# Second attention of a two-layer routed network: feature sums moved ahead, router steps moved and two conversions dropped

## The diff under test

The two feature sums follow `feature(1)` directly; the router's `indices` part comes behind them, its last part behind the product of the sums. The indices are compared as integers without a conversion to float, and the positions are reduced directly into integers, by a maximum in place of a sum (all but one of the 16 terms are zero), so that two DVE instructions per pair of tiles are gone in each router. The scaled `eb` factors of the sigmoid have two buffers in place of one. Waits are renumbered.

```diff
-        eb = sb("eb", [P, 4, NH])
+        eb = sb("eb", [P, 2, 4, NH])
-        PICK, RANK, GATE = 10, 4, 4
+        PICK, RANK, GATE = 9, 4, 3
-            def as_float(t, h, g, k):
+            def one_hot(t, h, g, k):
                 dve.wait_ge(r["picked"], k + 5)
-                dve.tensor_scalar(r["tf"][:, h, :, :], r["ti"][:, h, :, 0:2], 1.0, None, ALU.mult
-                                  ).then_inc(r["picked"], 1)
+                dve.tensor_tensor(r["hot"][:, h, :, :, :],
+                                  expert_id[:, :].unsqueeze(1).unsqueeze(1).to_broadcast([P, 2, TOPK, E]),
+                                  r["ti"][:, h, :, 0:TOPK].unsqueeze(3).to_broadcast([P, 2, TOPK, E]),
+                                  ALU.is_equal).then_inc(r["picked"], 1)
...
             def summed(t, h, g, k):
+                if r["layer"] == 1 and t >= 4:
+                    dve.wait_ge(r["sent"][h], 16 * (t - 1 - 2 * h))
                 dve.wait_ge(r["placed"], k + 3)
-                dve.reduce_sum(r["pf"][:, h, :], r["sel"][:, h, :, :, :].rearrange("p i k e -> p (i k) e"),
-                               AX_X).then_inc(r["placed"], 1)
+                dve.reduce_max(r["at"][:, g if r["layer"] == 0 else h, :],
+                               r["sel"][:, h, :, :, :].rearrange("p i k e -> p (i k) e"), AX_X).then_inc(r["placed"], 1)
...
             def stored(t, h, g, k):
-                if r["layer"] == 1 and t >= 4:
-                    dve.wait_ge(r["sent"][h], 16 * (t - 1 - 2 * h))
-                dve.wait_ge(r["placed"], k + 4)
-                dve.tensor_scalar(r["at"][:, g if r["layer"] == 0 else h, :], r["pf"][:, h, :], 1.0, None, ALU.mult
-                                  ).then_inc(r["gated"], 1)
...
# send0 (POOL)
+                pool.wait_ge(router0["placed"], RANK * (g + 1))
# send1 (POOL)
-                    pool.wait_ge(router1["gated"], GATE * g + 3)
+                    pool.wait_ge(router1["placed"], RANK * (g + 1))
# beta_parts (ACT); eb[:, ...] becomes eb[:, b % 2, ...] throughout
-                after(act, d_sum, DS * (t - 1) + 5)
+                after(act, d_sum, DS * (t - 2) + 5)
# first attention's loop (DVE)
-                (6, places[1]), (5, picks[2]), (3, moments2), (5, picks[3]), (6, places[2]), (0, masked),
-                (5, picks[4]), (6, places[3]), (2, inverse), (5, picks[5]), (0, negated), (2, add_attended),
+                (6, places[1]), (5, picks[2]), (3, moments2), (6, places[2]), (0, masked),
+                (5, picks[3]), (6, places[3]), (2, inverse), (5, picks[4]), (0, negated), (2, add_attended),
# second attention's loop (DVE)
-                (3, feature(1)), (8, places[3]), (7, picks[2]), (3, feature_sums), (7, picks[3]), (3, sums_product),
+                (3, feature(1)), (3, feature_sums), (7, picks[2]), (3, sums_product), (8, places[3]),
                 (6, norm5), (3, sigmoid_product), (3, sigmoid_inverse), (0, measure3), (3, sigmoid), (4, measure4),
-                (7, picks[4]), (3, qk_reduced), (4, moments4), (7, picks[5]), (3, coefficient), (1, scale3),
+                (7, picks[3]), (3, qk_reduced), (4, moments4), (7, picks[4]), (3, coefficient), (1, scale3),
```

More of the change, by code:

```diff
@@ L289, in router @@
                 "ti": sb(n + "ti", [P, 2, 2, 8], U32),
-                "tf": sb(n + "tf", [P, 2, 2, 2]),
                 "hot": sb(n + "hot", [P, 2, 2, 2, E]),
@@ L297, in router @@
                 "sel": sb(n + "sel", [P, 2, 2, 2, E]),
-                "pf": sb(n + "pf", [P, 2, 4]),
                 "at": sb(n + "at", [P, NT // 2 if layer == 0 else 2, 4], I32),
@@ L357, in indices, with both @@
                                   top[:, :, 0:1].to_broadcast([P, 2, 2]), ALU.subtract).then_inc(r["picked"], 1)
-            def as_float(t, h, g, k):
+            def one_hot(t, h, g, k):
                 dve.wait_ge(r["picked"], k + 5)
-                dve.tensor_scalar(r["tf"][:, h, :, :], r["ti"][:, h, :, 0:2], 1.0, None, ALU.mult
-                                  ).then_inc(r["picked"], 1)
-            def one_hot(t, h, g, k):
-                dve.wait_ge(r["picked"], k + 8)
[L366 to L372, removed]
+                dve.tensor_tensor(r["hot"][:, h, :, :, :],
+                                  expert_id[:, :].unsqueeze(1).unsqueeze(1).to_broadcast([P, 2, TOPK, E]),
+                                  r["ti"][:, h, :, 0:TOPK].unsqueeze(3).to_broadcast([P, 2, TOPK, E]),
+                                  ALU.is_equal).then_inc(r["picked"], 1)
+            def both(t, h, g, k):
+                dve.wait_ge(r["picked"], k + 8)
                 after(dve, r["rank"], g - 1)
@@ L375, in both @@
                                   ALU.add).then_inc(r["picked"], 1)
-            return [of_group(part, PICK) for part in (add_bias, largest, indices, as_float, one_hot, both)]
+            return [of_group(part, PICK) for part in (add_bias, largest, indices, one_hot, both)]
         def of_group(part, steps):
@@ L901, in beta_parts @@
                 act.wait_ge(d_b, t + 1)
-                act.activation(eb[:, 0, :], beta, ACT.Relu, scale=-1.0).then_inc(d_eb, 1)
-                act.activation(eb[:, 1, :], beta, ACT.Abs).then_inc(d_eb, 1)
+                act.activation(eb[:, b % 2, 0, :], beta, ACT.Relu, scale=-1.0).then_inc(d_eb, 1)
+                act.activation(eb[:, b % 2, 1, :], beta, ACT.Abs).then_inc(d_eb, 1)
                 act.wait_ge(d_eb, 3 * t + 2)
-                after(act, d_sum, DS * (t - 1) + 5)
-                act.activation(eb[:, 2:4, :], eb[:, 0:2, :], ACT.Exp, scale=-1.0).then_inc(d_eb, 1)
+                after(act, d_sum, DS * (t - 2) + 5)
+                act.activation(eb[:, b % 2, 2:4, :], eb[:, b % 2, 0:2, :], ACT.Exp, scale=-1.0).then_inc(d_eb, 1)
             def values_turned(t, b, q):
@@ L1219, in sigmoid_product @@
                 dve.wait_ge(d_sum, DS * t + 2)
-                dve.scalar_tensor_tensor(sums[:, 2, :], eb[:, 3, :], 1.0, sums[:, 1, :], ALU.add, ALU.mult
+                dve.scalar_tensor_tensor(sums[:, 2, :], eb[:, b % 2, 3, :], 1.0, sums[:, 1, :], ALU.add, ALU.mult
                                          ).then_inc(d_sum, 1)
@@ L1228, in sigmoid @@
                 dve.wait_ge(d_sum, DS * t + 4)
-                dve.tensor_tensor(sums[:, 4, :], sums[:, 3, :], eb[:, 2, :], ALU.mult).then_inc(d_sum, 1)
+                dve.tensor_tensor(sums[:, 4, :], sums[:, 3, :], eb[:, b % 2, 2, :], ALU.mult).then_inc(d_sum, 1)
             def qk_reduced(t, b, q):
```

## What the kernel has to compute

```python
# second attention: one step from a zero state for 16 heads of 64
q = elu(q) + 1; k = elu(k) + 1
q = q / sum(q); k = k / sum(k)             # the kernel: the two feature sums
v_ins = sigmoid(beta) * v
out = (v_ins (x) k) @ q                    # = sigmoid(beta) * (q . k) * v
# router, both layers
scores = softmax(x @ Wr + br)              # 16 experts
top_vals, top_idx = top_k(scores, 2)       # then only these two experts are applied
```

## Where the time went without the edit

| | before |
|---|---|
| median of 3 runs | 563.19 us (563.03 to 563.72) |
| the profiled execution: its own time, its span | 561.84 us, 560.1 us |
| granted TensorE clock, mean | 0.915 |
| busy: PE, DVE, ACT, POOL | 446.0, 378.8, 263.3, 250.5 us |
| the chain that ended last: PE, DVE, issue | 48%, 32%, 9% of the span |
| steps of L361 and L440 (the conversions) in that chain, one pair of tiles | 0.07 and 0.08 us |

### One profiled run, no edit

The page is one execution under the profiler, slowest core; times in us unless marked ns, Lnnn a source line. Parts: engine busy times, 40 slices in busy tenths (PEclk is TensorE's granted clock), DMA queues, the critical chain, the costliest instruction groups (busy, mean ns, idle before and its releaser), DMA issues.

```text
span 560.1 us, 10568 instructions
## 1 busy us (share of the span) xinstructions
PE 446.0 (80%) x2430; PEld 306.0 (55%) x2430; DVE 378.8 (68%) x1213; ACT 263.3 (47%) x666; POOL 250.5 (45%) x322
## 2 busy tenths in 40 slices
PE   4899724999999964898977889878666788999950
PEld 3677512777777752455544545545532565777740
DVE  6879940455555552989999999998834635655636
ACT  3267501444444424567656856556223115655630
POOL 3106770244444443434546648446467101655560
PEclk9999855999999996899999989898778999999995
DMA  7999873111114407713305300000002020222107
GB/s 247 344 266 261 225 132 74 49 54 54 48 57 137 130 8 202 181 34 69 92 6 119 82 2 19 6 16 20 3 31 87 22 69 14 76 79 74 50 17 225
DMA packets 63421, 51.53 MB, mean 92 GB/s; under 512 B 9180, under 2 KB 54733, under 8 KB 63234
## 3 DMA queue, kind: packets, MB, share of 16 engines
q1 hardware_dynamic: 56434, 40.86, 28.2%
q0 software_dynamic: 5056, 8.48, 4.5%
q10 hardware_dynamic: 1872, 1.52, 1.2%
HBM read 37.19 MB, written 15.60 MB: 94 GB/s over the span
## 4 chain that ended last, share of the span: by engine, by line
PE 48%; DVE 32%; issue 9%; DMA 4%; POOL 3%; ACT 2%; SPq 0%; DVEq 0%; POOLq 0%; ACTq 0%
PE bank L1513 14%; PE bank L1528 8%; DVE qk_sums L1210 6%; PE bank L1605 4%; PE bank L1559 4%; PE bank L1667 4%; PE bank L1521 4%; POOL sorted_tokens L724 2%; DVE work L1247 2%; DVE work L1203 2%; PE bank L1506 2%; PE bank L1659 2%; DVE ln_stats L258 2%; DVE router_dx L354 2%; PE bank L1635 2%
## 5 line engine op out<-in xcount | busy, mean ns | idle before, releaser
L733 POOL DMA_INDIRECT results<-work x94 | 91.6, 975 | 139.5 <-DVE work L1180 76.2
L1166 DVE TENSOR_TENSOR work<-bank,bias_big 128x512 f32<-128x512 f32 (+1 forms) x94 | 57.2, 608 | 94.0 <-PE bank L1513 93.1
L1559 PE MATMUL bank<-late,work 128*128 128x512 f32 x192 | 99.0, 646 | 2.4 <-ACT work L881 2.2
L865 ACT ACTIVATE work<-bank,mcol 128x128 f32<-128x128 f32 x94 | 43.1, 458 | 116.4 <-PE bank L1506 116.4
L1513 PE MATMUL bank<-big,work 128*128 x188 | 91.4, 568 | 3.8 <-ACT work L865 3.8
L1559 PEld LDWEIGHTS bank<-late,work 128*128 128x128 f32 x192 | 35.1, 202 | 32.3 <-issue 28.8
L1528 PE MATMUL bank<-big,work 128*128 x376 | 49.7, 275 | 0.0
L1528 PEld LDWEIGHTS bank<-big,work 128*128 128x128 f32 x376 | 45.7, 192 | 0.1
L724 POOL DMA_INDIRECT sorted_tokens<-late,router_at x32 | 31.3, 979 | 27.2 <-DVE late L1115 17.8
L774 POOL DMA_INDIRECT sorted_tokens<-rows,router_at x32 | 31.4, 980 | 13.9 <-issue 8.2
L1513 PEld LDWEIGHTS bank<-big,work 128*128 128x128 f32 x188 | 28.9, 194 | 13.3 <-issue 13.3
(11 more groups left out here) (225 smaller groups left out, 993.0 us busy)
## 6 DMA issues: line engine op xcount, KB each, us to landing
work<-sorted_tokens SPq DMA_DIRECT2D x94, 65.0 KB, 1.8
big<-in_w SPq DMA_DIRECT2D x48, 88.0 KB
big<-in_W SPq DMA_DIRECT2D x1, 4096.0 KB
bias_big<-in_b SPq DMA_DIRECT2D x16, 256.0 KB
big<-results SPq DMA_DIRECT2D x16, 256.0 KB, 3.4
sorted_tokens<-zeros SPq DMA_DIRECT2D x2, 975.0 KB, 22.0
sorted_tokens<-zeros SPq DMA_DIRECT2D x24, 65.0 KB, 2.9
late<-in_WqkvbT SPq DMA_DIRECT2D x1, 1544.0 KB
```

The lines of the kernel that those rows point to most:

```text
L733: pool.indirect_dma_start(ys[l], bass.IndirectOffsetOnAxis(xg[b][:, D:D + 1].bitcast(I32), 0), yo[b], None, bounds_check=TOPK * T - 1, oob ...
L865: act.activation(xgT[b % 2], bank[:, ends[b % 2], 0:P], ACT.Identity, bias=scale_shift[0], scale=scale_shift[1]).then_inc(e_xTc, 1)
L1166: dve.tensor_tensor(hb[b % 2][:, 0:width], bank[:, 1 + b % 2, 0:width], bias_big[:, bass.ds(e * width, width)], ALU.add).then_inc(e_hb, 1)
L1559: last = pe.matmul(bank[:, 2 * k + i, :], h3T[b], Wqkvb[:, k * HD + i * 512:k * HD + (i + 1) * 512], start=True, stop=True)
```

## Forecast, written ahead of the run

DVE was taken to bound the second attention. 1.9 us a group, 11.4 us for six, plus under 1 us for the conversions, made about 12 us less: 551.5 us, range 547.5 to 556.

## Measured

New time over old: 0.9742, so faster.

| | before | after |
|---|---|---|
| median (lowest to highest), 4 runs each | 563.11 us (563.02 to 563.72) | 548.55 us (547.82 to 548.61) |
| ratio, 95% interval | | 0.9742 (0.9717 to 0.9767) |
| the profiled execution: its own time, its span | 561.84 us, 560.1 us | 548.54 us, 546.8 us |
| granted TensorE clock, mean | 0.915 | 0.922 |

The kernel is 14.56 us faster by the medians. The two profiled executions are 13.3 us apart, since that of before was 1.3 us under its median, and what follows accounts for those 13.3 us.

The account below looks back on a forecast made before the run.

Parts of the forecast that it names:

- the collision that the prediction named: Second attention: the router's subtraction, 0.17 us as a rule, takes 2.27 us at worst, ending with POOL's 2.36 us product.
- What is lost now: Second attention, six of eight groups: subtractions lose about 2.4 us each, 2.27 less 0.17 plus some 0.3 of the second.
- What is given back: Second attention: moved subtractions fall beside POOL's two adds of 0.98 us in all, costing 0.5 us a group.
- The conversions: Router: dropping them takes 0.15 us a group off the chain, under 1 us in all.
- The first layer's router: First layer: POOL's scatters set the pace behind this router, so nothing was counted there.
- The rival: Second attention: PE already limits the long step, gain returns as DVE waits, scatters delayed about 2 us: 565 us; slower 0.02.

## Review

### Why the prediction was right, and where its terms were off

The main cause: in six of the eight router groups of the second layer, one of two small subtractions on DVE stood still for the length of POOL's feature product, about 2.3 us, and DVE sets the pace there, busy for 117.8 us of 122.0. The new order puts the reduction of the feature sums, which the product does not slow, into that time. The subtractions of the second attention fell from 15.7 to 3.2 us, by 12.5 us; the profiled spans differ by 13.3. With the product cut to 16 of 1024 columns, and nothing else changed, the kernel took 549.2 us; with the new order alone 550.2 us; the kernel before took 562.7 us beside these two. The change as a whole takes 548.6 us, from 563.1. This is the collision that the prediction named.

The Trainium skill, in the page "SBUF — State Buffer", section "SBUF: two separate sides", has the mechanism: GpSimd and a DVE instruction with two SBUF inputs take turns at a shared pair of ports, and the one that starts first "gets the pair for the whole instruction; the other fully blocks". The traces agree: a subtraction of 32 columns that reads two operands from SBUF, the on-chip memory, and begins 0.14 us behind the product lasts 2.27 us and ends with it, and a reduction of 2048 elements that reads one lasts 2.28 us beside the same product.

Point by point: the prediction's sum was 14.4 us lost to the product now, less 3 us given back where the moved subtractions meet POOL's adds, and under 1 us for the dropped conversions: about 12 us, so 551.5 us.

- **What is lost now**, put at 2.4 us in each of six groups, was slightly too much: the group it was taken from is one where both subtractions were caught. In all groups together the subtractions took 15.7 us where undisturbed ones take 8 x 0.33 = 2.6, so 13.1 us were to be had.
- **What is given back**, put at 0.5 us a group beside POOL's adds, is the term that was mis-sized. The subtractions gave back 3.2 - 2.6 = 0.6 us in all: 0.2 us in each of the first three groups, since only one of the two adds holds a subtraction up, and only until that add's end; in the last three no adds are left at that point. In the same three groups the normalisation of the rows, which now meets the second add, took 0.48 to 0.49 us for 0.34 before, another 0.4 us. That makes 1.0 us for 3. The prediction took the collision with the adds for the rule from one row, and did not ask how long the gathered results still come in.
- **The conversions**, put at under 1 us, are not shown to have given it. Over the five intervals between the six product starts the kernel with the new order alone took 106.6 us and the whole change 106.1, one execution each: 0.5 us. Without the new order they gave nothing that can be measured, with 563.3 us against 562.7, and neither did the second buffer of the decay factors, although it took away ACT's longest wait, 31.6 us in 13 pieces.
- **The first layer's router** was left out of the sum, rightly: up to 276 us nothing moved.
- **The rival**, that PE is the limit behind DVE and takes the gain back, did not come true: in two steps PE had 18.5 us of work in 23.1 us before, and has 18.9 in 21.5 after. The single long step, with PE busy for 11.70 of 12.57 us, looked fuller than it was a limit, for the step behind it held only 6.97 us of PE's work in 10.45. In one place, though, PE did set the pace before, from 378.8 to 389.8 us, part of it at the lower level of its clock (granted: 0.82 of the upper). The interval with that place gained 3.0 us where the one ahead of it gained 2.2; no term of the prediction had these 0.8 us (an estimate from the two).

Together these make up the difference of the profiled spans: 12.5 less 0.4, and 0.8 and 0.5 more, is 13.4 for 13.3 us.

The median came out 2.95 us below the point given, and inside the range. About 2.0 us of that are the give-back that did not happen, and 0.8 us the place where PE had set the pace; the loss put 1.3 us too high works the other way; and the medians lie 1.3 us further apart than the profiled executions, which is less than the spread of the kernel before (560.4 to 566.0 us in 13 executions). The mechanism was right; that the point came so near is in part luck, since a loss put too high covered part of a give-back put too high.

### What to carry to other kernels

When a tiny DVE instruction has a median of 0.17 us and a maximum of 2.3 us, look for what POOL runs from its start to its end: such a stall is counted as busy time and shows in no list of waits. Then arrange the order, not the amount of work: put a reduction of a single tile behind whatever releases a long POOL instruction, and the short ones with two operands in SBUF before or after. A DVE instruction that reads one of its two operands from a bank (PSUM) may do as well: the feature stages of before took 1.19 to 1.23 us in all 32 executions, many of them beside POOL operations of 0.46 us, but no run here has one beside a long product. Moving the victims out of the way on either side gave nearly the same time here (550.2 and 551.6 us); a long wait of an engine that has time to spare, as ACT's of 31.6 us, gave nothing.

### What the runs showed of the hardware

- The stall ends with the POOL instruction that causes it, not with POOL's stretch of work. In the kernel after, POOL's two adds ran from 278.53 to 278.99 us and from 279.07 to 279.52 us; the subtraction that met the first lasted from 278.65 to 279.03 us, and the next one, from 278.96 to 279.11 us, went through in the gap between them in its usual 0.15 us.
- Which of the two subtractions is hit depends on some 0.1 us. In the second group of the kernel before, product and first subtraction start together at 299.71 us; the first takes 0.17 us and the second 2.35. That second one reads both its operands from one tile, so it is the number of operands that goes with the stall here, not that of tiles.

```profile
299.71 2.42 POOL L750 TENSOR_TENSOR big<-big 128x1024 f32<-128x1024 f32 x1
299.71 0.17 DVE L354 TENSOR_TENSOR router_dx<-router_lg,router_top 128x32 f32<-128x32 f32 x1
299.80 2.35 DVE L356 TENSOR_TENSOR router_dx<-router_top 128x4 f32<-128x4 f32 x1
```

- An instruction with one operand isn't always free of it. The normalisation of the rows takes 0.34 us as a rule, but beside an add of POOL it took 0.50 us before (258.38 us) and 0.49 us after, beside the second of the two adds above:

```profile
279.12 0.49 DVE L273 TENSOR_SCALAR rows<-xres,ln_mv,ln_r 128x128 f32<-128x128 f32 x1
```

The Trainium skill, in "VectorE: DVE Perf Modes", section "Mode 2×_2P — use both read ports for one tensor", says that an fp32 `tensor_scalar` on SBUF can read one tile through both ports. That would fit these 0.49 us; no run here tests it.
